# Windowed attention with transposed scores, a soft bound for each row in place of its maximum, and roots spread by transfers

**Trace summary.** One profiled execution on the slowest core, in us unless ns is written; L12 is line 12 of the kernel. 1 busy time (PEld: TensorE's weight loads), 2 busy tenths in 40 slices (PEclk: granted clock), 3 DMA queues, 4 the chain that ended last, 5 costly groups with the idle time before them and its releaser, 6 DMA issues.

```text
span 1070.0 us, 29727 instructions
## 1 busy us (share of the span) xinstructions
PE 951.6 (89%) x11164; PEld 494.4 (46%) x11164; DVE 838.6 (78%) x1707; ACT 721.8 (67%) x1073; POOL 837.4 (78%) x1033
## 2 busy tenths in 40 slices
PE   2799999999999999999999999999975998998960
PEld 2455555555555555555555555555541332232310
DVE  1599999999999999999999999999981256665655
ACT  0566766676667666766676667666733999999960
POOL 4589999999999999999999999999972046555656
PEclk9999999999999999999999999999995999999975
DMA  6112222222222222222222222222213368788855
GB/s 47 50 45 64 83 62 63 65 84 61 63 67 76 67 63 68 81 62 64 67 75 67 65 65 83 61 64 65 65 41 98 97 174 240 239 246 245 241 175 187
DMA packets 80529, 104.16 MB, mean 97 GB/s; under 512 B 33764, under 2 KB 35204, under 8 KB 80388
## 3 DMA queue, kind: packets, MB, share of 16 engines
q1 hardware_dynamic: 62420, 85.37, 28.6%
q0 software_dynamic: 17584, 16.90, 5.9%
q10 hardware_dynamic: 384, 0.00, 0.1%
HBM read 51.04 MB, written 34.28 MB: 80 GB/s over the span
## 4 chain that ended last, share of the span: by engine, by line
PE 54%; ACT 16%; issue 11%; DVE 11%; DMA 5%; POOL 1%; SPq 1%; DVEq 0%; POOLq 0%; ACTq 0%
PE bank L274 14%; PE bank L339 6%; PE bank L331 6%; PE bank L294 6%; PE bank L317 6%; PE bank L324 5%; ACT placed L633 5%; DVE PT L407 4%; ACT r_a L394 4%; DVE smax L456 4%; ACT r_a L396 4%; PE bank L603 4%; DMA placed<-root_scratch 4%; PE bank L612 2%; PE bank L289 1%
## 5 line engine op out<-in xcount | busy, mean ns | idle before, releaser
L541 POOL TENSOR_SCALAR placed<-kn,const_sb 128x512 f32<-128x512 f32 x512 | 344.2, 694 | 23.6 <-DVE kn L498 23.6
L274 PE MATMUL bank<-placed,PT 128*32 128x144 f32 x4096 | 152.9, 290 | 21.5 <-DVE PT L407 6.0
L274 PEld LDWEIGHTS bank<-placed,PT 128*32 128x32 f32 x4096 | 116.6, 110 | 85.8 <-issue 59.1
L680 POOL TENSOR_TENSOR m_y<-placed,m_x 128x512 f32<-128x512 f32 x64 | 81.4, 1272 | 93.6 <-DVE placed L659 93.5
L633 ACT ACTIVATE placed<-bank,fc_b 128x1024 f32<-128x1024 f32 x128 | 136.4, 1128 | 13.8 <-PE bank L603 13.6
L294 PEld LDWEIGHTS bank<-placed,qm 128*32 128x32 f32 x4096 | 104.0, 109 | 80.1 <-issue 80.1
L294 PE MATMUL bank<-placed,qm 128*32 128x128 f32 x4096 | 138.4, 276 | 0.0
L555 POOL TENSOR_TENSOR x<-ln_z,xT 128x512 f32<-128x512 f32 x64 | 130.2, 2034 | 5.3
L519 POOL TENSOR_TENSOR o_sum<-OT 128x256 f32<-128x256 f32 x128 | 93.9, 734 | 39.9 <-DVE OT L439 39.8
L603 PE MATMUL bank<-m_x,w 32*128 32x512 f32 x512 | 104.6, 708 | 20.8 <-ACT placed L633 10.8
L653 DVE TENSOR_SCALAR placed<-bank,fc_b 128x512 f32<-128x512 f32 x64 | 47.6, 743 | 82.2 <-PE bank L612 81.9
(11 more groups left out here) (109 smaller groups left out, 1775.8 us busy)
## 6 DMA issues: line engine op xcount, KB each, us to landing
X<-x SPq DMA_DIRECT2D x64, 256.0 KB, 2.8
placed<-v_sb SPq DMA_DIRECT2D x512, 32.0 KB, 2.0
x_scratch<-x SPq DMA_DIRECT2D x64, 256.0 KB, 2.3
m_x<-x_scratch SPq DMA_DIRECT2D x64, 256.0 KB, 5.5
placed<-root_scratch POOLq DMA_DIRECT2D x64, 256.0 KB, 6.7
y<-Y SPq DMA_DIRECT2D x64, 256.0 KB, 5.2
root_scratch<-root SPq DMA_DIRECT2D x11, 64.0 KB
const_sb<-constants SPq DMA_DIRECT2D x1, 639.5 KB
```

Of the source, the lines that this page charges most:

```text
L274: mm = nc.tensor.matmul(bank[32 * g:32 * g + 32, 6 + n // 2, (n % 2) * VW:(n % 2 + 1) * VW], PT[:, st * 128 + g * 32:st * 128 + g * 32 + 3 ...
L541: last = nc.gpsimd.tensor_scalar(kblk[:, v % 2, :, j * N:(j + 1) * N], kn[:, v % 2, :].rearrange("p (w m) -> p w m", m=N), cst["c_mask_row ...
```

**Timings so far.**

| | before |
|---|---|
| time, median of 3 runs | 1077.26 us (1073.68 to 1077.75) |
| the profiled execution: its time, its span | 1071.88 us, 1070.0 us |
| PE busy | 951.6 us, 89% |
| VectorE (DVE) busy | 838.6 us, 78% |
| ScalarE (ACT) busy | 721.8 us, 67% |
| GpSimd (POOL) busy | 837.4 us, 78% |
| chain of waits, by engine | PE 54%, ACT 16%, issue 11%, DVE 11%, DMA 5% |
| input of a step, 256 KB, issue to landing | 2.8 us |
| one placement of V, 32 KB, issue to landing | 2.0 us |

**Task.**

```python
xs = roll(x, (-8, -8)); xw = windows of 4 x 4          # 8192 windows, N = 16 tokens, C = 32
q, k, v = heads(xw @ qkv_w.T + qkv_b)                  # k without a bias
qn, kn = q / max(|q|, 1e-12), k / max(|k|, 1e-12)
attn = (qn @ kn.T) * exp(min(logit_scale, log 100)) + 16 * sigmoid(table[rel_index])
out = softmax(attn) @ v @ proj_w.T + proj_b            # the shift's mask is zero here
x = x + layernorm(out, norm1)
h = gelu(x @ fc1_w.T + fc1_b) @ fc2_w.T + fc2_b
y = x + layernorm(h, norm2)
```

**Patch.** Scores are computed transposed: keys on the output partitions, queries in the columns. k is masked into two copies (km), q is placed block by block (qblk). P then needs no transpose. The maximum of a row is replaced by a bound: ScalarE writes exp(score / 4) in bf16, two small matmuls sum it over the keys of a query, a Ln of 32 rows follows, and one bf16 matmul for each half subtracts four times that logarithm and adds the bias in the same pass; only then comes the Exp. The sums of squares go to rows 0 to 31 (q), 32 to 63 (k) and 64 to 95 (a) of one bank by matmuls with 32 columns, followed by one Ln and one Exp over up to 96 rows; three transfers of 256 KB a step spread the roots to 128 partitions. q, k and a are evicted from PSUM before they are squared. LayerNorm's scaling and the residual add of attention move from GpSimd to VectorE, with the shift put into the MLP stage (fc1's bias, and one more GpSimd pass over m_x in each MLP step). Lags grow: scores t-2, values t-3, projection t-4, x1 t-5. The attention and MLP buffers share one region. The order of the channels of q and k changes in the setup.

```diff
 # transfers (SyncE)
+            if on(t, 0):
+                wait(eng, "roots_ready", t + 1)
+                wait(eng, "kn_done", t)
+                eng.dma_start(r_k, roots[32:48, :].unsqueeze(1).broadcast_to([16, HD, COLS])).then_inc(S["rk_in"], 16)
+                wait(eng, "qn_done", t)
+                eng.dma_start(r_q, roots[0:16, :].unsqueeze(1).broadcast_to([16, HD, COLS])).then_inc(S["rq_in"], 16)
+            if on(t, A_LAG):
...
+                eng.dma_start(r_a, roots[64:64 + GROUPS, :].unsqueeze(1).broadcast_to([GROUPS, C, COLS])
+                              ).then_inc(S["ra_in"], 16)
 # TensorE, in the order of a step
+                nc.tensor.matmul(qa_ps, wq[:, :], xt, start=True, stop=True).then_inc(S["q_ready"], 1)
+                row_sums_of(t - 3, 0)
+                nc.tensor.matmul(k_ps, wk[:, :], xt, start=True, stop=True).then_inc(S["k_ready"], 1)
+                row_sums_of(t - 3, 1)
...
+                finish_of(t - 3, 0)
+                finish_of(t - 3, 1)
...
+                nc.tensor.matmul(qa_ps, wp[:, :], o_sum, start=True, stop=True).then_inc(S["a_ready"], 1)
+                values_of(t - 3, 0)
...
+                    mm = nc.tensor.matmul(st_ps[0:32, :], cst["c_fold_head"], sq_q, start=True, stop=True,
+                    mm = nc.tensor.matmul(st_ps[32:64, :], cst["c_fold_head"], sq_k, start=True, stop=True,
+                    mm = nc.tensor.matmul(st_ps[64:96, :], cst["c_fold_chan"], sq_a, start=True, stop=True,
+                scores_of(t - 2, 0)
+                values_of(t - 3, 1)
+                scores_of(t - 2, 1)
-                nc.tensor.matmul(s_ps[half], query_sel[:, :], bias3[:, :], start=True, stop=False,
-                nc.tensor.matmul(st_ps, cst["c_head_ones"][:, :], sq_q[:, :], start=True, stop=True
-                nc.tensor.matmul(st_ps, cst["c_head_ones"][:, :], sq_k[:, :], start=True, stop=True
-                nc.tensor.matmul(st_ps, cst["c_chan_mean"][:, :], sq_a[:, :], start=True, stop=True
 # the two new kinds of matmul
+            def row_sums_of(s, half):
...
+                nc.tensor.matmul(st_ps[96:128, :], row_sel[:, 32 * half:32 * half + 32], row_exp[:, half, :],
+                                 start=(half == 0), stop=(half == 1), skip_group_check=True).then_inc(S["row_ready"], 1)
+            def finish_of(s, half):
+
+                wait(eng, "lnrow_done", s + 1)
+                nc.tensor.matmul(s_ps[half], finish[:, cols(half)], shift[:, :], start=False, stop=True,
 # ScalarE, in the order of a step
+                row_exp_of(t - 3, 1)       # exp(score / 4), bf16
+                nc.scalar.activation(sq_q, q_ev[:, t % 2, :], ACT.Square).then_inc(S["sqq_ready"], 1)
+                nc.scalar.activation(shift[96:128, :], st_ps[96:128, :], ACT.Ln).then_inc(S["lnrow_done"], 1)
+                nc.scalar.activation(sq_k, k_ev[:, t % 2, :], ACT.Square).then_inc(S["sqk_ready"], 1)
+                for half in range(2):
...
+                    nc.scalar.activation(P[:, half, :], s_ps[half], ACT.Exp).then_inc(S["p_ready"], 1)
+                nc.scalar.activation(a_ev[:, s % 2, :], qa_ps, ACT.Identity, bias=proj_b[:, 0:1]).then_inc(S["aev_done"], 1)
+                nc.scalar.activation(sq_a, a_ev[:, s % 2, :], ACT.Square).then_inc(S["sqa_ready"], 1)
...            (two copies of v)
+                nc.scalar.activation(roots[rows, :], st_ps[rows, :], ACT.Ln, scale=LN_SCALE, bias=sum_bias[rows, 0:1]
+                nc.scalar.activation(roots[rows, :], roots[rows, :], ACT.Exp, scale=-0.5, bias=undo_bias[rows, 0:1]
+                row_exp_of(t - 2, 0)
 # VectorE, in the order of a step
+                transpose_values(t - 4, 1)
+                nc.vector.tensor_scalar(q_ev[:, t % 2, :], qa_ps, chan[:, BQ:BQ + 1], None, ALU.add
+                nc.vector.tensor_copy(k_ev[:, t % 2, :], k_ps).then_inc(S["kev_done"], 1)
...            (xT of step t + 1)
+                nc.vector.tensor_tensor(kn, k_ev[:, s % 2, :], r_k, ALU.mult).then_inc(S["kn_done"], 1)
+                nc.vector.tensor_tensor(qn, q_ev[:, s % 2, :], r_q, ALU.mult).then_inc(S["qn_done"], 1)
+                nc.vector.scalar_tensor_tensor(ln_t, a_ev[:, s % 2, :], chan[:, G1:G1 + 1], r_a, ALU.mult, ALU.mult
+                nc.vector.tensor_tensor(
+                    x1[:, s % 2, :].rearrange("p (i s r w) -> p i s r w", i=TILES, s=WS, r=WS), natural(ln_t),
+                    natural(xT[:, s % XT_RING, :]), ALU.add).then_inc(S["x1_ready"], 1)
+                invert_sums(s, 0)
+                mask_sums(s, 0)
+                scale_values(s, 0)
+                transpose_values(s, 0)
+                invert_sums(s, 1)
+                mask_sums(s, 1)
+                scale_values(s, 1)
-                nc.vector.transpose(PT[:, cols], P[:, cols]).then_inc(S["pt_ready"], 1)
-                nc.vector.tensor_reduce(smax[:, half, :], s_ps[half].rearrange("p (c m) -> p c m", m=N), AX_X, ALU.max
-                nc.vector.tensor_tensor(P[:, half * 512:(half + 1) * 512].rearrange("p (c m) -> p c m", m=N),
 # GpSimd: both add_heads, km (2 passes), qblk (8 passes); in the MLP stage
-                nc.gpsimd.tensor_scalar(ln_z[:, :], ln_t[:, :], chan[:, G1:G1 + 1], x1_shift[:, 0:1],
+                nc.gpsimd.tensor_scalar(m_x[:, s % X_RING, :], m_x[:, s % X_RING, :], y_shift[:, 0:1], 0.0,
+                                        ALU.add, ALU.add).then_inc(S["mx_shifted"], 1)
```

More of the change, by code:

```diff
@@ L40 @@
 VW = (BLOCKS + 1) * N
-ATTN_UNROLL = 6
+X_LEAD, LAST_LAG = 2, 5
+XT_RING = 7
+A_LAG = 4
 F_RING, X_RING = 18, 18
+WORK_SLOTS = 33
 GROUP = 6
@@ L82, in constants @@
             fold[gg * C:(gg + 1) * C, n, GROUPS * n + gg] = 1 / C
+    row_sel, finish = np.zeros((128, 2, 32), np.float32), np.zeros((128, 2, 128), np.float32)
+    for half in (0, 1):
+        row_sel[p, half, 8 * half + p // N] = row_sel[p, half, 16 + 8 * half + p // N] = 1
+        finish[96 + 8 * half + p // N, half, p] = -4
+        for n in range(3):
+            finish[32 * n + p % 32, half, p] = 1
     return {
-        "c_head_ones": same(HD),
+        "c_fold_head": (p[:, None] // HD == np.arange(32)[None]).astype(np.float32),
+        "c_fold_chan": (p[:, None] // C == np.arange(32)[None]).astype(np.float32) / C,
         "c_chan_mean": same(C) / C,
@@ L157, in window_block, with taker, take @@
[L157 to L160, removed]
+        shift = sb("shift", [128, 512], BF16)
+        sum_bias, ln_eps, undo_bias = (sb(n, [128, 1]) for n in ("norm_bias", "ln_eps", "undo_bias"))
+        work = sb("work", [128, WORK_SLOTS * COLS])
+        def taker(region, slots):
+            free = iter(range(slots))
+            def take(n):
+                first = [next(free) for _ in range(n)][0]
+                return region[:, first * COLS:(first + n) * COLS].rearrange("p (u n) -> p u n", n=COLS)
+            return take
@@ new lines, in window_block @@
+        attn_buf = taker(work, WORK_SLOTS)
+        X, xT = attn_buf(2), attn_buf(XT_RING)
+        sq_q, sq_k, sq_a, r_q, r_k, r_a, qn, kn, o_sum, ln_t = (attn_buf(1)[:, 0, :] for _ in range(10))
+        q_ev, k_ev, a_ev = attn_buf(2), attn_buf(2), attn_buf(2)
+        P, On, OT, x1 = attn_buf(2), attn_buf(2), attn_buf(2), attn_buf(2)
+        roots = sb("roots", [96, COLS])
+        row_exp = sb("row_exp", [128, 2, COLS], BF16)
+        v_sb = sb("v_sb", [64, 3, 2, 2, TILES * GROUPS, N])
+        km = sb("km", [128, 2, TILES * WPG, 2, N])
@@ L166, in window_block @@
[L166 to L182, removed]
@@ L184, in window_block @@
-        m_x, m_f = sb("m_x", [128, X_RING, COLS]), mlp_buf(F_RING)
-        hid = mlp_buf(2 * GROUPS)
+        mlp_buf, mlp_work = taker(placed, (KSIZE + VSIZE) // COLS), taker(work, WORK_SLOTS)
+        m_x, m_y, Y = mlp_work(X_RING), mlp_work(2), mlp_work(2)
+        m_f, hid = mlp_buf(F_RING), mlp_buf(2 * GROUPS)
         m_sq, m_r, m_t = mlp_buf(2), mlp_buf(3), mlp_buf(2)
-        m_y = sb("m_y", [128, 2, COLS])
         log_var, root = sb("log_var", [128, 128]), sb("root", [128, 3, 128])
-        Y = sb("Y", [128, 2, COLS])
@@ L191, in window_block @@
         bank = ctx.enter_context(nc.psum_tensor("bank", [128, 8, 512], F32))
-        q_ps, k_ps, va_ps, st_ps = (bank[:, n, :] for n in range(4))
+        qa_ps, k_ps, v_ps, st_ps = (bank[:, n, :] for n in range(4))
         s_ps = [bank[:, 4, :], bank[:, 5, :]]
@@ L217, in carrier @@
             eng.sem_inc(S["pool_passed"], 1)
-        def schedule(eng, step, unroll, depth):
-            for t in range(STEPS + depth):
-                step(t // unroll, t % unroll)
         def on(t, lag):
[L226 to L245, removed]
-            if on(t, 0):
-                u = v % 2
-                wait(eng, "pv_ready", 2 * (t - 1))
-                wait(eng, "v_copied", t + 1)
+            return 0 <= t - lag < STEPS
@@ new lines, in attn_loads @@
+        def attn_loads(eng, t):
+            if on(t, -X_LEAD):
+                s = t + X_LEAD
+                wait(eng, "xT_ready", s - 1)
```

(148 more changed lines are left out.)

327 lines of the change are left out of this document (115 added, 212 removed).

**Estimate beforehand.** The prediction took a loop through three engines, about 11.0 us a step against 11.89 before, to bind attention. From 1077 us it took 57 for 64 steps and added 6 for pipeline drain: 1026 us, range 990 to 1078.

**After the run.** Run time went up by 52.3%.

| | before | changed |
|---|---|---|
| time, median | 1075.47 us (4 runs) | 1636.47 us (4 runs, 1634.48 to 1641.29) |
| ratio, 95% interval | | 1.5228, 1.5168 to 1.5288 |
| profiled execution: time, span | 1071.88, 1070.0 us | 1637.32, 1635.7 us |
| start of the last store of x1 (the attention stage is over) | 815.9 us | 1344.1 us (+528.2) |
| from there to the end of the span (the MLP stage) | 254.1 us | 291.6 us (+37.5) |

The forecast was 1026 us, range 990 to 1078. Two places hold the loss: 528 us in attention, 38 us in the MLP stage. Beside the earlier trace rows, TensorE is busy for only 62% of the attention window and every other engine for less than half of it, TensorE's granted clock is 0.80 on average, and the share of the DMA engines has doubled from 0.24.

A forecast was written before the change was run, and what follows sets the result against it.

The forecast's parts named there:

- should land in time, since an input of that size takes 2.8 us: Attention stage: the root transfers, three of 256 KB a step, were to arrive without delaying the step.
- GpSimd gets one more pass of about 0.7 us in each MLP step, where it has room: MLP stage: the added GpSimd pass was to fit, with the some 300 us of setup and MLP left unchanged.
- The three new sums should cost one, about 1.1 us: TensorE in attention: three 32-column sums of squares, in different column groups, were to run side by side in about 1.1 us.
- The loop of 11.0 us a step, through ScalarE and the sums, in which VectorE was not to bind: Attention step: q eviction, seven ScalarE passes, sums, scores, values, scalings and transpose total 10.8 us, with handoffs about 11.0.
- 57 us gained in the stage, 6 given back: Attention stage: 0.9 us gained a step gives 57 us over 64 steps; two extra pipeline drain steps return about 6.
- The strongest way to the other side: Attention: sums not overlapping, or a residual add of 2 us on VectorE; a 12.7 us step, about 1130 us; slower 0.13.

**Why the prediction was wrong.**

The forecast was 1026 us, faster with a chance of 0.82; the kernel took 1636 us. The main cause of the measured outcome is one transfer, r_a. It reads the LayerNorm root out of four adjacent SBUF partitions, each 32 times, and moves 256 KB at 25 GB/s: in the drain of the pipeline it lands after 12.2 us, among the others of its step after 16.7 us. With nothing changed but the distance of the four rows (and the constant matrix that puts the sums there), 4 partitions in place of 1, it moved 97 GB/s, landed in the drain after 4.45 us, and the kernel took 1237 us in place of 1636. With all three root transfers left out the kernel took 1075 us.

- **The step that failed** was the sentence that the root transfers "should land in time, since an input of that size takes 2.8 us". It priced a transfer by its bytes. The input goes from DRAM to 128 partitions; these go out of 4 or 16 partitions, and the source set their rate: 25 GB/s from 4 neighbours, 94 from 16, 142 from 32, 97 from 4 that stand apart. The Trainium skill, page "SBUF — State Buffer", section "Door 1: The DMA port swizzle", says that the partitions of a group of four, such as 64 to 67, share a port for transfers, and gives about 27 GB/s for one port. The traces agree at one port (25) and at four (94 with 16 engines, with 109 as the page's figure); for the eight that 32 rows reach, the 142 GB/s stay well under its 218. The Trainium skill, page "DMA: Bandwidth & Descriptors", section "Rules for kernel authors", says that an outermost dimension under 16 bounds the number of engines, so that four rows use at most four. The shares of 0.23 and 0.26 agree, but with the rows apart the same four engines moved 97 GB/s, so their number was not what held r_a at 25.
- **What the delay did.** The queue that issues r_a also issues V, the input and the store of x1 in order. With the slow transfer outstanding, four of eight issues of V took 2.7 to 4.0 us in place of 0.59, ScalarE could not overwrite the roots, and VectorE waited 152 us for r_a in 400. From the first store of x1 to the last, a step grew from 11.6 to 19.7 us. TensorE, idle between its bursts, had a mean granted clock of 0.80, and it was 0.50 where the value matmuls of a half took 2.18 us, which is 1.19 at full clock. r_k and r_q (the roots of k and q), read from 16 adjacent rows each, had a smaller part: with r_a alone read from 16 rows the kernel took 1251 us, with all three read from 32 rows 1087 us, and r_a's own further gain is in that difference.
- **"GpSimd gets one more pass of about 0.7 us in each MLP step, where it has room".** This was the second missed term. The pass took 2.0 us and filled GpSimd to 255.6 of 286 us, and the MLP stage grew by 37.5 us. As a multiply and add it took 0.7 us, and the stage was 3 us longer than before the change. I had taken the price from passes with other operations.
- **"The three new sums should cost one, about 1.1 us".** The overlap came, though not in full. The changed kernel's timeline shows the passes for q (L341) and k (L344) running at the same time:

```profile
614.56 0.59 PE L341 MATMUL bank<-work,const_sb 128*32 128x512 f32 x1
...
614.57 0.59 PE L344 MATMUL bank<-work,const_sb 128*32 128x512 f32 x1
...
615.07 0.62 PE L348 MATMUL bank<-work,const_sb 128*32 128x512 f32 x1
```

  The sum of a starts half a microsecond later, so its second pass begins at 615.52 and all three end about 1.55 us after the first began, 0.5 us over the forecast, with scores already running beside it.
- **The loop of 11.0 us a step, through ScalarE and the sums, in which VectorE was not to bind.** With all three transfers read from 32 rows one step of the chain took 11.44 us, where it took 11.89 before the change. It is another loop than the one that the forecast added up: it goes through the projections of q and k and then through VectorE's list up to the first scaling of the values. LayerNorm's multiply and the residual add take 1.11 and 1.41 us there; in the changed kernel, where GpSimd mostly stood idle beside them, they took 0.76 and 1.04. The root transfers are not the reason, for with them left out the two still took 1.18 and 1.42 us in the median. The Trainium skill, page "GPSIMD Engine Reference", section "1. Specifications", says that GpSimd contends with VectorE instructions that read two SBUF inputs; the longer times fit that, but no run isolated it.
- **57 us gained in the stage, 6 given back.** With the 32 rows attention ends 21 us earlier than before the change, not 51. From the first store of x1 to the last it gains (815.9 - 82.6) - (794.7 - 87.9) = 26.5 us, or 0.42 us a step in place of 0.9; the first store comes 5.3 us later. So the part that was given back was about right, though the forecast gave no working for its 6 us, and the gain of a step was forecast at twice its size.

```profile
L258 SPq DMA_DIRECT2D x_scratch<-x x64: 319/579/1193, 82.6 to 815.9; - x64
...
L238 SPq DMA_DIRECT2D x_scratch<-work x64: 325/333/808, 87.9 to 794.7; - x64
```

- **The strongest way to the other side** was named as sums that don't overlap or a residual add of 2 us. Half a microsecond of the first came, and the add took 1.04 us in the changed kernel. The root transfers were dismissed by one number.

With both faults mended the kernel takes 1052 us, 0.9801 times the one before (0.9764 to 0.9838). The scheme of the change is worth some 20 us; two details of it, the rows that the root transfers read and the pair of adds on GpSimd, cost 1636 - 1052 = 584 us.

**What to carry to other kernels.**

Price a transfer inside SBUF by the partitions that it reads, not by its bytes or by a load from DRAM of the same size: a broadcast out of a few rows that stand side by side is slow, and repeating the rows at the source (free here, since the matmul's 32 columns were paid for) or spacing them mends it. When a run mends something, ask which of the two things that it moved was the cause; here the share of the DMA engines and their rate together spoke against the first answer, and a run that moved only one of the two decided. A queue that issues in order hands one slow transfer on to all that stand behind it, and any buffer read by a transfer holds up the engine that must rewrite it.

**What the runs showed of the hardware that was not expected.**

- A transfer of 256 KB within SBUF, while no other ran: 25 GB/s from 4 adjacent partitions on four engines, 97 GB/s from 4 partitions that are 4 apart on four engines, 94 GB/s from 16 adjacent ones, 142 GB/s from 32. A packet of 2 KB took about 310, 84, 312 and 141 ns in the median; in the last case the packets ranged from 84 to 446 ns.
- GpSimd's scalar pass over 128 x 512 f32 took 2.0 us with two adds and 0.70 us with a multiply and an add (medians 2002 and 702 ns); multiply and multiply took 0.69 us in the kernel before. Why two adds are slow is open.
- SyncE took about 0.6 us for each issue of a transfer; while slow transfers were outstanding one issue took up to 4.2 us.
- VectorE's multiply of two SBUF tiles with a scalar and its strided add, 128 x 512 f32, took 0.75 and 1.04 us in the median where GpSimd mostly stood idle beside them, and 1.18 and 1.41 us in the kernel whose root transfers read 32 rows. That GpSimd is the cause is not shown.
